# Two layer normalisations per layer split into two halves of four token tiles, the first scaled on ScalarE

### What is the reference?

```
def _layernorm(x, axis=-1, eps=1e-05):
    m = jnp.mean(x, axis=axis, keepdims=True)
    v = jnp.var(x, axis=axis, keepdims=True)
    return (x - m) / jnp.sqrt(v + eps)

x = _layernorm(x + attention_0(x))      # causal, 16 heads of 16
x = _layernorm(x + mixture_0(x))        # 8 experts, 2 chosen, and a shared part
x = _layernorm(x + attention_1(x))      # rotary, not causal
x = _layernorm(x + mixture_1(x))        # 4 experts with a capacity of 256 tokens
```

### Which lines change?

Each normalisation is done in two halves of four tiles. After the statistics of tile 4, DVE calls the new `invert(0)`: it waits for the Sqrt of tiles 0 to 3, takes their reciprocal and computes shift = -mean x reciprocal, and goes on with tile 5. ACT scales tiles 0 to 3 by an Identity activation with that reciprocal as its scale and the shift as its bias, then does the Sqrt of tiles 4 to 7. DVE scales tiles 4 to 7 as before. There are two counters of scaled tiles in place of one. In the two attentions the turned quarters move to PSUM banks 3 to 6 (from 4 to 7), as banks 5 and 6 are still being read when tiles 0 to 3 are turned. In mixture 0 the statistics of each tile follow its last add directly.

```diff
@@ attention
-        norm = NormStage(nc, ctx, mem, f"a{layer}")
+        norm = NormStage(nc, ctx, mem, f"a{layer}", first_bank=3)
@@ NormStage
+        self.shift_ready = sem("norm_shifted")
+        self.normed = [sem("normed0"), sem("normed1")]
...
+    def wait_normed(self, engine, tiles):
+        engine.wait_ge(self.normed[tiles > 4], tiles if tiles <= 4 else tiles - 4)
...
     def statistics(self, dve, t):
         self.count = norm_statistics(dve, self.stats, self.mv, self.mem["x"][:, t, :], t, self.step, self.count)
+        if t == 4:
+            self.invert(dve, 0)
+
+    def invert(self, dve, g):
+        tiles = slice(4 * g, 4 * g + 4)
+        dve.wait_ge(self.std_ready, g + 1)
+        dve.reciprocal(self.rstd[:, tiles], self.std[:, tiles]).then_inc(self.rstd_ready, 1)
+        dve.wait_ge(self.rstd_ready, g + 1)
+        if g:
+            for t in range(4, NT):
+                dve.tensor_scalar(self.mem["x"][:, t, :], self.mem["x"][:, t, :], self.mv[:, t, 0:1], self.rstd[:, t:t + 1],
+                                  ALU.subtract, ALU.mult).then_inc(self.normed[1], 1)
+            return
+        dve.scalar_tensor_tensor(out=self.shift[:, tiles], in0=self.mv[:, tiles, 0], scalar=-1.0, in1=self.rstd[:, tiles],
+                                 op0=ALU.mult, op1=ALU.mult).then_inc(self.shift_ready, 1)
...
     def scalar(self, act):
-        act.wait_ge(self.step, 2 * NT)
-        act.activation(self.std[:, :], self.mv[:, :, 1], ACT.Sqrt, ...)
+        for g in range(2):
+            tiles = slice(4 * g, 4 * g + 4)
+            act.wait_ge(self.step, 8 * (g + 1))
+            act.activation(self.std[:, tiles], self.mv[:, tiles, 1], ACT.Sqrt, ...)
+            if g == 0:
+                act.wait_ge(self.shift_ready, 1)
+                for t in range(4):
+                    act.activation(x[:, t, :], x[:, t, :], ACT.Identity, bias=self.shift[:, t:t + 1], scale=self.rstd[:, t:t + 1]
+                                   ).then_inc(self.normed[0], 1)
...
     def vector(self, dve):
-        dve.wait_ge(self.std_ready, 1)
-        dve.reciprocal(self.rstd[:, :], self.std[:, :]).then_inc(self.rstd_ready, 1)
-        dve.wait_ge(self.rstd_ready, 1)
-        for t in range(NT):
-            dve.tensor_scalar(...).then_inc(self.normed, 1)
+        self.invert(dve, 1)
@@ mixture_0
-            def add_up(c, b):
+            def add_up(c, b, last=False):
...
+                    if last:
+                        dve.wait_ge(added, c * NT + NT + (t + 1))
+                        norm.statistics(dve, t)
...
-            add_up(CH - 1, 1)
-            dve.wait_ge(added, NT * (CH + 1))
-            for t in range(NT):
-                norm.statistics(dve, t)
+            add_up(CH - 1, 1, last=True)
             norm.vector(dve)
@@ mixture_1
-                sp.wait_ge(norm.normed, t + 2)
+                norm.wait_normed(sp, t + 2)
```

More of the change, by code:

```diff
@@ L671, with __init__ @@
 class NormStage:
-    def __init__(self, nc, ctx, mem, name, last=False):
-        self.mem, self.last, self.count = mem, last, 0
+    def __init__(self, nc, ctx, mem, name, first_bank=4, last=False):
+        self.mem, self.last, self.count, self.first_bank = mem, last, 0, first_bank
         sb = lambda n, shape: ctx.enter_context(nc.sbuf_tensor(f"{n}_{name}", shape, F32))
@@ L678, in __init__ @@
         self.stats, self.mv = sb("stats", [P, 2, 6]), sb("mv", [P, NT, 2])
-        self.std, self.rstd = sb("std", [P, NT]), sb("rstd", [P, NT])
+        self.std, self.rstd, self.shift = sb("std", [P, NT]), sb("rstd", [P, NT]), sb("shift", [P, NT])
         self.step, self.std_ready, self.rstd_ready = sem("stat_step"), sem("std_ready"), sem("rstd_ready")
-        self.normed, self.turned, self.high, self.low = sem("normed"), sem("x_turned"), sem("xt_high"), sem("xt_low")
+        self.shift_ready = sem("norm_shifted")
@@ L683, in bank @@
+        self.normed = [sem("normed0"), sem("normed1")]
+        self.turned, self.high, self.low = sem("x_turned"), sem("xt_high"), sem("xt_low")
+    def wait_normed(self, engine, tiles):
+        engine.wait_ge(self.normed[tiles > 4], tiles if tiles <= 4 else tiles - 4)
     def bank(self, n):
-        return self.mem["ps"][:, (4 + n) * HALF:(5 + n) * HALF]
+        return self.mem["ps"][:, (self.first_bank + n) * HALF:(self.first_bank + n + 1) * HALF]
     def statistics(self, dve, t):
         self.count = norm_statistics(dve, self.stats, self.mv, self.mem["x"][:, t, :], t, self.step, self.count)
-    def scalar(self, act):
-        act.wait_ge(self.step, 2 * NT)
-        act.activation(self.std[:, :], self.mv[:, :, 1], ACT.Sqrt, bias=self.mem["eps"][:, :]).then_inc(self.std_ready, 1)
+        if t == 4:
+            self.invert(dve, 0)
@@ new lines, in scalar @@
+    def scalar(self, act):
+        x = self.mem["x"]
+        for g in range(2):
+            tiles = slice(4 * g, 4 * g + 4)
+            act.wait_ge(self.step, 8 * (g + 1))
+            act.activation(self.std[:, tiles], self.mv[:, tiles, 1], ACT.Sqrt, bias=self.mem["eps"][:, :]).then_inc(self.std_ready, 1)
+            if g == 0:
[3 more added lines that the diff above has]
+                                   ).then_inc(self.normed[0], 1)
@@ L700, in tensor @@
             k, g = n % 2, n // 2
-            pe.wait_ge(self.normed, 4 * (g + 1))
+            self.wait_normed(pe, 4 * (g + 1))
             for t in range(4):
@@ L707, in vector @@
     def vector(self, dve):
-        x = self.mem["x"]
-        dve.wait_ge(self.std_ready, 1)
-        dve.reciprocal(self.rstd[:, :], self.std[:, :]).then_inc(self.rstd_ready, 1)
-        dve.wait_ge(self.rstd_ready, 1)
-        for t in range(NT):
-            dve.tensor_scalar(x[:, t, :], x[:, t, :], self.mv[:, t, 0:1], self.rstd[:, t:t + 1],
-                              ALU.subtract, ALU.mult).then_inc(self.normed, 1)
+        self.invert(dve, 1)
         if not self.last:
```

### What does the profiler show before the change?

One profiled execution on the slowest core, in us unless ns is written; L12 is line 12 of the kernel. 1 busy time (PEld: TensorE's weight loads), 2 busy tenths in 40 slices (PEclk: granted clock), 3 DMA queues, 4 the chain that ended last, 5 costly groups with the idle time before them and its releaser, 6 DMA issues. The chain is left out here.

```text
span 712.2 us, 13062 instructions
## 1 busy us (share of the span) xinstructions
PE 610.8 (86%) x4908; PEld 428.8 (60%) x4908; DVE 525.2 (74%) x1046; ACT 353.5 (50%) x678; POOL 144.1 (20%) x268
## 2 busy tenths in 40 slices
PE   3899999995599999849889999999998449999985
PEld 2745555554378888748644444444445228988985
DVE  5788888865757776675598999999946787667425
ACT  3227777771344334411217888888884322544530
POOL 4244555550112222123200111111110000000000
PEclk9959999997699999959957999999999557979999
DMA  4625555523121111002702434433322111123001
GB/s 158 76 73 79 86 83 88 82 62 83 59 75 44 44 44 44 0 1 64 84 1 34 59 53 63 66 52 57 56 60 81 54 59 60 60 63 115 2 1 59
DMA packets 23272, 42.48 MB, mean 60 GB/s; under 512 B 12992, under 2 KB 14384, under 8 KB 21936
## 3 DMA queue, kind: packets, MB, share of 16 engines
q1 hardware_dynamic: 18992, 35.96, 25.5%
q0 software_dynamic: 3136, 5.63, 2.4%
q10 hardware_dynamic: 1088, 0.13, 0.1%
HBM read 23.38 MB, written 4.95 MB: 40 GB/s over the span
## 5 line engine op out<-in xcount | busy, mean ns | idle before, releaser
L466 ACT ACTIVATE probs<-ps 128x512 f32<-128x512 f32 x448 | 213.4, 563 | 79.5 <-PE ps L383 79.0
L359 PE MATMUL ps<-k_stack,q_stack 62*128 62x512 f32 x448 | 175.0, 468 | 7.3 <-DVE row_max L559 3.0
L383 PE MATMUL ps<-q_stack,k_stack 64*128 64x512 f32 x448 | 161.0, 437 | 10.0 <-ACT probs L466 6.3
L562 DVE TENSOR_REDUCE row_max<-ps 128x1 f32<-128x1024 f32 x128 | 149.9, 1214 | 16.9 <-PE ps L359 16.9
L383 PEld LDWEIGHTS ps<-q_stack,k_stack 64*128 64x128 f32 x448 | 76.4, 190 | 82.4 <-ACT probs L466 65.3
L398 PE MATMUL ps<-probs,v_ones 128*32 128x256 f32 (+7 forms) x2048 | 116.3, 344 | 1.8 <-POOL probs L517 1.1
L359 PEld LDWEIGHTS ps<-k_stack,q_stack 62*128 62x128 f32 x448 | 80.5, 200 | 37.6 <-DVE row_max L562 16.8
L559 DVE CUSTOM_DVE_ANT_0 y_sums<-ps,wide_mask 128x1024 f32<-128x1024 f32 (+7 forms) x128 | 91.3, 754 | 13.8 <-PE ps L359 12.7
L398 PEld LDWEIGHTS ps<-probs,v_ones 128*32 128x32 f32 x2048 | 51.4, 110 | 44.4 <-issue 14.1
L517 POOL TENSOR_SCALAR_AFFINE_SELECT probs<-probs 128x128 f32<-128x128 f32 x128 | 38.1, 303 | 48.2 <-ACT probs L466 46.7
L866 POOL TENSOR_TENSOR w_chunk_l_m<-y_sums,w_chunk_h_m 128x512 fp32r<-128x512 f32 (+1 forms) x24 | 24.2, 1032 | 104.7 <-ACT w_chunk_h_m L924 97.4
(11 more groups left out here) (201 smaller groups left out, 1182.5 us busy)
## 6 DMA issues: line engine op xcount, KB each, us to landing
y_sums<-in_w_experts SPq DMA_DIRECT2D x8, 1024.0 KB, 4.8
y_sums<-in_w_chunks SPq DMA_DIRECT2D x12, 384.0 KB, 3.0
q_stack<-part_rows SPq DMA_DIRECT2D x32, 128.0 KB, 3.4
k_stack<-part_rows SPq DMA_DIRECT2D x32, 128.0 KB, 3.9
head_sums<-sums POOLq DMA_DIRECT2D x28, 128.0 KB, 2.0
q_stack<-part_rows SPq DMA_DIRECT2D x32, 64.0 KB, 4.0
k_stack<-part_rows SPq DMA_DIRECT2D x32, 64.0 KB, 4.0
q_stack<-max_rows SPq DMA_DIRECT2D x128, 2.0 KB
```

The costliest lines, as they stand in the source:

```text
L359: mm = pe.matmul(scores_bank(s, a, b), stack("q_stack", h, slice(0, TOP))[:, qt * P:(qt + 1) * P], stack("k_stack", h, slice(0, TOP))[:, a ...
L383: pe.matmul(bank(at % 3, 0, b - a), stack("k_stack", h, slice(0, SIDE))[:, kt * P:(kt + 1) * P], stack("q_stack", h, slice(0, SIDE))[:, a: ...
L466: act.activation(probs[:, t % 4, a:b], bank(at % 3, 0, b - a), ACT.Exp).then_inc(exp_done, 1)
L562: dve.tensor_reduce(row_max[:, h % 2, qt:qt + 1], scores_bank(s, 0, end), AX.X, ALU.max).then_inc(scores_free, 1)
```

### How long did it take before?

| what | value |
|---|---|
| median of three runs | 714.93 us |
| profiled execution | 713.89 us |
| its span from first to last instruction | 712.2 us |
| PE busy | 610.8 us (86%) |
| DVE busy | 525.2 us (74%) |
| ACT busy | 353.5 us (50%) |
| POOL busy | 144.1 us (20%) |
| mean granted TensorE clock | 0.902 of full speed |

### Faster or slower?

Faster: a run takes 0.65% less time than it did.

The changed kernel took **710.02 us** (median of five runs, 709.71 to 713.25). The kernel before took 714.93 us (five runs beside them, 714.24 to 717.68). The ratio is 0.9935, 95% interval 0.9906 to 0.9964: faster by 4.9 us by the medians, by 2.6 to 6.7 us by the interval. Forecast were 709.2 us and a range of 707.0 to 713.2.

What follows compares the result with a forecast made beforehand. It took the ends of the four normalisations as the bound, where PE runs out of work and the next part cannot begin. Gains of 1.33 (a0), 1.60 (m0), 1.43 (a1) and 1.33 (m1), together 5.7, gave 709.2 us; range 707.0 to 713.2.

Steps and rivals of the forecast that it cites:

- The tail: In a0, m0 and a1, last bn_aggr to last xt_l falls to 5.30 us; gross gains 1.67, 1.77 and 1.77.
- `invert(0)`: On DVE between tiles 4 and 5: reciprocal and shift add 0.34 us, bounds 0.20 and 0.48; hidden in m1.
- Identity: On ACT, scaling tiles 0 to 3: 0.62 us each, 2.48 for four, free while the cover lasts.
- The cover of 2.98: In a0 on ACT: time from the Identities' possible start, 181.92, to the second Sqrt, due at 184.90.
- m0's order: In m0, statistics between the last adds end 0.17 us later, at 311.67 against 311.50, so m0 gains 1.60.
- m1: At the kernel's end four of eight scalings go and the last store is issued earlier: gain 1.33 us.
- the landing: The last store's landing in m1 may gain some 0.3 us more; left out of the sum, kept for the range.
- POOL in m0: Rival: POOL's long subtraction blocks m0's statistics, costing 4.0 us; total 713.2, chance 0.05.
- The function table: Rival: on ACT, Identity needs another table than Sqrt, two loads of 1.28 us each time; total 715.1, chance 0.04.
- The clock: Behind a0, m0, a1: forecast keeps the whole earlier start; rival loses half, gain 3.0 us, total 711.9, chance 0.13.
- The bounds: For the whole kernel, the forecast's own bounds, without rivals: 707.4 to 710.2 us, from `invert(0)`, m1 and the base.
- A sentence that holds only at 1.2 GHz: In a0, m0 and a1, scalings saved on DVE gain nothing by themselves, as PE began after the fourth already.

Runs made afterwards that it cites:

- after: The changed kernel as first measured and traced, against the kernel before: 710.02 us, ratio 0.9935.
- e1: The changed kernel run once more without an edit: 710.65 us, ratio 0.9929 to the kernel before.
- e3: The changed kernel, but DVE scales the first four tiles too, with no Identity on ACT and no shift: 712.99 us, ratio 0.998 to the kernel before.
- e9: The kernel before, unedited, traced again on another chip: 712.84 us in one run.
- e10: The kernel before, unedited, traced a third time, on another chip than the first: 714.17 us in one run.
- e2: The changed kernel, but PE waits for all eight scaled tiles before it turns any: 714.67 us, ratio 0.9994 to the kernel before.
- e12: The e2 kernel run again on another chip, for its routers: 715.07 us in one run.
- e4: The changed kernel plus 26 unread matmuls on PE in each of a0, m0 and a1: 703.52 us, ratio 0.9834 to the kernel before.
- e8: e4 plus unread matmuls in both output projections, before mixture 0's last down projection and mixture 1's gather: 702.26 us, ratio 0.9827 to the kernel before.
- e5: The changed kernel with m0's old order, all eight adds before all statistics: 710.66 us, ratio 0.994 to the kernel before.
- e11: As e7 with fewer added matmuls, in m0 and ahead of the turning: 706.87 us, ratio 0.9922 to the kernel before.
- e7: The kernel before plus 30 unread matmuls on PE in each of a0, m0 and a1: 711.68 us, ratio 0.9963 to the kernel before.

### Why was the prediction right, point by point?

- **The tail.** Its pieces gave 5.30 us; 5.34 was measured in a0, m0 and a1, in the three traces that have these halves at the same clock (after, e1, e3; 5.35 at most). The gains of length came out at 1.34 in a0 and 1.44 in a1, for 1.33 and 1.43. That they agree to 0.01 is luck: the tails gained 0.04 less than was counted and what was put in cost 0.05 less, and against e9 and e10 the gains are 1.44 and 1.45 in a0, 1.19 and 1.25 in a1.
- **`invert(0)`.** Taken at 0.34 us, it measured 0.26 (184.47 to 184.73), inside its bounds of 0.20 and 0.48. From the reciprocal to the shift it is 0.18, not 0.24, and the small shift instruction delays the next one by 0.08, not 0.10. From the first add to the end of the last bn_aggr a0 takes 0.29 longer than before (8.30 against 8.01).
- **Identity.** Estimated at 0.62 us; the eight in the attentions had a median of 586 ns, and four in a row end after 2.08, not 2.48, as they overlap at their ends. The cover of 2.98 was right: 2.98 us from the first Identity to the second Sqrt (184.85 to 187.83).
- **m0's order.** The step put adds and statistics at 0.17 us longer. They were 8.86 from the first add to the last bn_aggr, against 8.89 before, so m0 gained 1.76 rather than 1.60: a tile took 1.06 us (306.63 to 307.69), not 1.08, and `invert(0)` less than was counted. But the price depends on PE: in e9 and e10 the old order took 8.1 us, and against those m0 gained only 1.0. A stretch of 1 us within the last chunk's adds shows why, in the kernel before (adds from 302.61; columns as in the earlier trace rows):

```profile
305.00:306.00 1.00, 1.00 (x7) 1.00 (x5) 0.88 (x2) 0.00 (x0) 1.00 (x1) 0.53 0.00 0
```

  and in e9 (adds from 304.90), where the down projection was at nearly full clock by then:

```profile
306.00:307.00 1.00, 1.00 (x10) 1.00 (x10) 0.82 (x3) 0.00 (x0) 1.00 (x1) 0.92 0.00 0
```

  The interleaved order took 8.85 to 8.87 in after, e1, e2, e12, e4 and e8 alike, at either clock, since DVE sets it. The prediction missed that this order is also what hides the Identities in m0 (e5).
- **m1.** 1.33 us was counted and 0.3 for the landing left out. The tail went from 6.29 to 4.62: 1.67, with all four landings at 2.2 us where before they took 2.2 to 2.5 (median 2.4). The 0.3 should have been in the sum. Two stores left before the last tile's add, as forecast: they were issued at 700.05 and 701.03, the add began at 703.28.
- **POOL in m0** fell: 0.43 us for a bn_stats beside POOL. By the Trainium skill (SBUF — State Buffer, "Who interferes with whom") GpSimd holds VectorE up only in a two-port mode or with two inputs in on-chip memory; the trace agrees, with 0.43 us for a bn_stats, which has one. The prediction took bn_stats to be safe for having one input; the trace of before had a row against that as a rule, between the two of the earlier trace rows: a tensor_scalar of 128x64 with one input (L804, at 209.03) took 0.46 us beside POOL, its like of 128x32 in the other mixture 0.18 without. Whether that one ran in a two-port mode no run shows. So the right forecast rested on less than it seemed to.
- **The function table** fell: no load stands between Sqrt and Identity, and the eight Sqrts go with four loads. The instructions of these two lines, with least, median and greatest ns of one and the first and last start:

```profile
L716 ACT ACT_TABLE_LOAD  x4: 1283/1283/1283, 175.6 to 685.4; - x4
L716 ACT ACTIVATE std_a<-mv_a,eps x4: 297/297/298, 183.6 to 560.0; 128x4 f32<-128x4 f32 x4
...
L720 ACT ACTIVATE x<-x,shift_a,rstd_a x8: 585/586/600, 184.8 to 558.5; 128x256 f32<-128x256 f32 x8
```

- **The clock.** The forecast had the whole earlier start kept, and a rival had half of it lost. What the routers show lies between, with 0.4 to 0.7 us for each of two as a tendency. If it holds, this is the one term that the sum lacked, and the total hides it, since m1's term was 0.34 too small and m0's 0.16 (against the first trace). The median came out 0.8 us above the forecast; that it is so near is partly luck, as the errors are of opposite sign and the same pair of kernels gave 3.9 us instead of 4.9 in e1.
- **The bounds.** By the terms that the prediction names, its own bounds end at 709.6 us (709.2 and 0.4 for `invert(0)`), not at 710.2. The measured 710.02 lies above 709.6 and inside the range that reaches to the rivals.
- **A sentence that holds only at 1.2 GHz:** that the scalings saved on DVE gain nothing by themselves in a0, m0 and a1. It was true of the kernel at hand (e2), and is wrong at full clock, where eight scalings are the path (e11).

### What carries over to other kernels?

When a reduction over tiles is followed by an elementwise step and a turning, split it where the consumer can start on a half, and give the first half's elementwise step to an engine that idles meanwhile; on the engine that does the reduction most of the gain went (e3, 0.998, beside e1's 0.9929). Count the cover to the tenth of a us: here 0.9 us was left, and four more Identities cost 0.95. And look at the granted clock ahead of each PE-bound part: filling PE's idle time with matmuls that nobody reads was worth more on top of the change (7.1 us between e1 and e4) than the change itself (4.9 and 3.9). In the kernel before it was worth less: ratios of 0.9963 in e7 and 0.9922 in e11, some 2.6 and 5.6 us.

### What was not expected of the hardware?

- With the same matmuls and PE fully busy, the router took between 2.9 and 5.3 us; one of its matmuls took 0.40 us where the granted clock was 1.00 and 0.63 where it was 0.50. With PE kept busy through the normalisation ahead of it, all eight routers (e4, e7, e8, e11) took 2.92 to 2.95.
- The start of a0 moved between 176.5 and 180.5 us from one profiled execution to another, while the changed kernel's lengths in a0, m0 and a1 repeated to 0.01 us in two executions (those of before, in three executions, to 0.3, in m0 to 0.8). A gain of 1 us is read from a stretch cut at the change, in more than one trace, and not from the span.
